# An eight-core audio tower: the scan's decays are written to PSUM, and the wave layer works on four waves at a time

### Which function is being tuned?

```python
def _L1_attn_ref(x, W_in, conv_w, conv_b, W_x, W_dt, b_dt, A_log, D, W_out, ln_g, ln_b):
    ...
    x_dbc = u_conv @ W_x
    B = x_dbc[..., :D_STATE]                    # D_STATE = 32
    C = x_dbc[..., D_STATE:2 * D_STATE]
    dt = x_dbc[..., 2 * D_STATE:]
    dt = jax.nn.softplus(dt @ W_dt + b_dt)
    A = -jnp.exp(A_log)
    dA = jnp.exp(dt[..., None] * A[None, None])
    dB = dt[..., None] * B[:, :, None, :]
    b = dB * u_conv[..., None]
    _, h = jax.lax.associative_scan(combine, (dA, b), axis=1)   # h[t] = dA[t] * h[t-1] + b[t]
    y = jnp.einsum('blds,bls->bld', h, C)
    ...

def _L2_ffn_ref(x, W, B_param, attn_cos, attn_sin, proj_cos_w, proj_sin_w):
    def _lookup_sin_cos(theta):                 # LUT_SIZE = 1024
        sin_t, cos_t = _lut_tables()
        idx = jnp.mod(jnp.round(theta * (LUT_SIZE / TWO_PI)), LUT_SIZE).astype(jnp.int32)
        return (sin_t[idx], cos_t[idx])
    wavelength = 1.0 + jnp.abs(W)
    theta = x[..., None, :] / wavelength + B_param
    sin_theta, cos_theta = _lookup_sin_cos(theta)
    cos_sum = jnp.sum(cos_theta * attn_cos, axis=-1)
    sin_sum = jnp.sum(sin_theta * attn_sin, axis=-1)
    out = jnp.einsum('bsn,dn->bsd', cos_sum, proj_cos_w) + jnp.einsum('bsn,dn->bsd', sin_sum, proj_sin_w)
    return jax.nn.silu(out)
```

### What was edited?

In the scan stage the decays no longer lie in three SBUF buffers but in two pairs of PSUM banks, and B and C have one bank each instead of three. TensorE's order changes with it: it writes the row of B three states ahead of the state whose products it sums, and the row of C of the next state just ahead of that sum. The zeros at the border between the two halves are set later, since PSUM is in use before.

In the wave stage one of 16 batches handles four waves. VectorE makes all four phases, rounds them once and masks them once. ScalarE takes the sine of the 1,468 indices, folds them with Abs (index minus half a turn), and takes the sine of the folded ones as the cosine. GpSimd has no work in the loop.

The scan stage:

```diff
@@ -989,7 +989,8 @@
 def selective_scan(nc, g):
 
     parts, states, conv = 2, 32, 4
-    B_BANKS, C_BANKS, Y_BANKS, DT_BANK, OUT_BANK, RING = (0, 1, 6), (2, 3, 7), (4, 5), 6, 7, 3
+    DECAY_BANKS, Y_BANKS, B_BANK, C_BANK, DT_BANK, OUT_BANK = (0, 2), (4, 5), 6, 7, 6, 7
+    RING = 3
     with ExitStack() as ctx:
         s = Stage(nc, ctx, "ssm")
         a_neg = s.sb("a_neg", [DIM, parts, states])
@@ -1001,7 +1002,8 @@
         bc_parts = [s.sb(f"bc_parts{n}", [96, FRAMES], BF16) for n in range(2)]
         bc_mid = [s.sb(f"bc_mid{n}", [96, FRAMES], BF16) for n in range(2)]
         bc_rest = [s.sb(f"bc_rest{n}", [96, FRAMES]) for n in range(2)]
-        d_a = [s.sb(f"d_a{p}", [DIM, parts, FRAMES]) for p in range(RING)]
+        d_a = [g.ps[:, bank:bank + 2, :].rearrange("p b c -> p (b c)")[:, 0:parts * FRAMES] for bank in DECAY_BANKS]
+        sides = len(d_a)
         b_lane = [s.sb(f"b_lane{p}", [DIM, FRAMES]) for p in range(RING)]
         h = [s.sb(f"h{p}", [DIM, parts, FRAMES]) for p in range(4)]
         hc = [s.sb(f"hc{p}", [DIM, parts, FRAMES]) for p in range(RING)]
@@ -1041,31 +1043,30 @@
                 ins.then_inc(x_ready, 1)
 
             def lanes_b(st):
-                wait_from(pe, b_copied, st - RING + 1)
-                nc.tensor.matmul(g.ps[:, B_BANKS[st % RING], 0:FRAMES], pick[:, st:st + 1].broadcast_to([96, DIM]),
+                wait_from(pe, b_copied, st)
+                nc.tensor.matmul(g.ps[:, B_BANK, 0:FRAMES], pick[:, st:st + 1].broadcast_to([96, DIM]),
                                  bc_parts[0][:, :], start=True, stop=True).then_inc(lane_b, 1)
 
             def lanes_c(st):
-                wait_from(pe, products_ready, st - RING + 1)
-                nc.tensor.matmul(g.ps[:, C_BANKS[st % RING], 0:FRAMES], pick[:, st:st + 1].broadcast_to([96, DIM]),
+                wait_from(pe, products_ready, st)
+                nc.tensor.matmul(g.ps[:, C_BANK, 0:FRAMES], pick[:, st:st + 1].broadcast_to([96, DIM]),
                                  bc_parts[1][:, :], start=True, stop=True).then_inc(lane_c, 1)
 
             pe.wait_ge(parts_ready, 1)
 
             pe.wait_ge(dt_row_read, 2)
             pe.wait_ge(c_copied, 1)
-            for st in range(RING + 1):
-                lanes_b(st)
+            lanes_b(0)
+            lanes_b(1)
             pe.wait_ge(c_parts_ready, 1)
-            for st in range(RING - 1):
-                lanes_c(st)
+            lanes_c(0)
+            lanes_b(2)
             for st in range(states):
-
-                if st + 2 < states:
-                    lanes_c(st + 2)
-                if st + 4 < states:
-                    lanes_b(st + 4)
+                if st + 3 < states:
+                    lanes_b(st + 3)
                 pe.wait_ge(products_ready, st + 1)
+                if st + 1 < states:
+                    lanes_c(st + 1)
                 for k in range(parts):
                     ins = nc.tensor.matmul(g.ps[:, Y_BANKS[k], 0:FRAMES], g.ident[:, :], hc[st % RING][:, k, :],
                                            start=(st == 0), stop=(st == states - 1))
@@ -1114,13 +1115,13 @@
             for st in range(states):
                 act.wait_ge(lane_b, st + 1)
                 wait_from(act, driven, st - RING + 1)
-                nc.scalar.copy(b_lane[st % RING][:, :], g.ps[:, B_BANKS[st % RING], 0:FRAMES]).then_inc(b_copied, 1)
+                nc.scalar.copy(b_lane[st % RING][:, :], g.ps[:, B_BANK, 0:FRAMES]).then_inc(b_copied, 1)
                 if st == 0:
                     act.wait_ge(dt_ready, 1)
                     act.wait_ge(starts_set, 1)
-                wait_from(act, scanned, st - RING + 1)
-                nc.scalar.activation(d_a[st % RING][:, 0, :], dt[:, 0, :], ACT.Exp, scale=a_neg[:, 0, st:st + 1])
-                nc.scalar.activation(d_a[st % RING][:, 1, 1:], dt[:, 1, 1:], ACT.Exp, scale=a_neg[:, 1, st:st + 1]
+                wait_from(act, scanned, st - sides + 1)
+                nc.scalar.activation(d_a[st % sides][:, 0:FRAMES], dt[:, 0, :], ACT.Exp, scale=a_neg[:, 0, st:st + 1])
+                nc.scalar.activation(d_a[st % sides][:, FRAMES + 1:], dt[:, 1, 1:], ACT.Exp, scale=a_neg[:, 1, st:st + 1]
                                      ).then_inc(decays_ready, 1)
 
             act.wait_ge(decays_ready, states)
@@ -1141,10 +1142,6 @@
         @block.vector
         def _(dve):
             done = Steps(dve, step)
-
-            for p in range(RING):
-                ins = nc.vector.memset(d_a[p][:, 1, 0:1], 0.0)
-            ins.then_inc(starts_set, 1)
             dve.wait_ge(g.ssm_loaded, 16 * 8)
             nc.vector.tensor_copy(pick[:, :], g.ssm_pick[:, :])
             norm.vector(dve)
@@ -1191,6 +1188,12 @@
             nc.vector.scalar_tensor_tensor(dt[:, :, :], u[:, :, :], 0.0, lnw[:, :, :], ALU.max, ALU.add).then_inc(dt_ready, 1)
             dve.wait_ge(dt_ready, 1)
             nc.vector.tensor_tensor(u[:, :, :], dt[:, :, :], uc[:, :, :], ALU.mult).then_inc(dt_ready, 1)
+
+            dve.wait_ge(c_copied, 1)
+            dve.wait_ge(proj_read, 2 * parts)
+            for p in range(sides):
+                ins = nc.vector.memset(d_a[p][:, FRAMES:FRAMES + 1], 0.0)
+            ins.then_inc(starts_set, 1)
             dve.wait_ge(c_left, 1)
             place_parts(nc.vector, done, bc_parts[1], bc_mid[1], bc_rest[1]).then_inc(c_parts_ready, 1)
 
@@ -1199,15 +1202,14 @@
                 dve.wait_ge(lane_c, st + 1)
                 wait_from(dve, summed, st - RING + 1)
                 nc.vector.tensor_tensor(hc[st % RING][:, :, :], h[st % 4][:, :, :],
-                                        g.ps[:, C_BANKS[st % RING], 0:FRAMES].unsqueeze(1).broadcast_to([DIM, parts, FRAMES]),
+                                        g.ps[:, C_BANK, 0:FRAMES].unsqueeze(1).broadcast_to([DIM, parts, FRAMES]),
                                         ALU.mult).then_inc(products_ready, 1)
 
             for st in range(states):
                 dve.wait_ge(driven, st + 1)
                 dve.wait_ge(decays_ready, st + 1)
                 flat = h[st % 4][:, :, :].rearrange("p k t -> p (k t)")
-                nc.vector.tensor_tensor_scan(flat, d_a[st % RING][:, :, :].rearrange("p k t -> p (k t)"), flat, 0.0, ALU.mult,
-                                             ALU.add).then_inc(scanned, 1)
+                nc.vector.tensor_tensor_scan(flat, d_a[st % sides], flat, 0.0, ALU.mult, ALU.add).then_inc(scanned, 1)
                 if st:
                     times_c(st - 1)
             times_c(states - 1)
```

The wave stage, cut:

```diff
@@ -1745,47 +1747,50 @@
...
-    rows = 32
-    halves, ring = waves // rows, 3
+    rows, pair = 32, 2
+    halves, batches = waves // rows, rows // pair
     SUM_BANK, OUT_BANK = 0, 1
+    T_RING, IDX_RING, FOLD_RING, WAV_RING = 2, 3, 2, 2
+    COS, SIN = 0, 1
+
...
-        t = [s.sb(f"t{p}", [DIM, halves, FRAMES]) for p in range(ring)]
-        idx = [s.sb(f"idx{p}", [DIM, 2, halves, FRAMES], I32) for p in range(ring)]
-        wav = [s.sb(f"wav{p}", [DIM, 2, halves, FRAMES]) for p in range(2)]
+        minus_pi, minus_half_pi, minus_half_turn = (s.sb(n, [DIM, 1]) for n in ("minus_pi", "minus_half_pi", "minus_half_turn"))
+        silu_first = s.sb("silu_first", [DIM, 1])
+        wide = [DIM, halves, pair, FRAMES]
+        t = [s.sb(f"t{p}", wide) for p in range(T_RING)]
+        idx = [s.sb(f"idx{p}", wide, I32) for p in range(IDX_RING)]
+        fold = [s.sb(f"fold{p}", wide) for p in range(FOLD_RING)]
+        wav = [s.sb(f"wav{p}", [DIM, 2, halves, pair, FRAMES]) for p in range(WAV_RING)]
...
-            for i in range(rows):
-                pe.wait_ge(wave_ready, i + 1)
-                for part in range(2):
-                    for half in range(halves):
-                        group = part * halves + half
-                        n = half * rows + i
-                        ins = nc.tensor.matmul(g.ps[group * rows:(group + 1) * rows, SUM_BANK, 0:FRAMES],
-                                               g.wave_pick[:, part, n * rows:(n + 1) * rows], wav[i % 2][:, part, half, :],
-                                               start=(i == 0), stop=(i == rows - 1))
+            for b in range(batches):
+                pe.wait_ge(wave_ready, b + 1)
+                for i in range(pair):
+                    for part in range(2):
+                        for half in range(halves):
+                            group, n = part * halves + half, wave_of(half, b, i)
+                            ins = nc.tensor.matmul(g.ps[group * rows:(group + 1) * rows, SUM_BANK, 0:FRAMES],
+                                                   g.wave_pick[:, part, n * rows:(n + 1) * rows],
+                                                   wav[b % WAV_RING][:, part, half, i, :], start=(b == 0 and i == 0),
+                                                   stop=(b == batches - 1 and i == pair - 1))
                 ins.then_inc(used, 1)
...
-            def make_phase(i):
-                if maker(i) != "scalar":
```

(138 more changed lines are left out.)

### What did one profiled run look like?

One profiled execution on the slowest core, in us unless ns is written; L12 is line 12 of the kernel. 1 busy time (PEld: TensorE's weight loads), 2 busy tenths in 40 slices (PEclk: granted clock), 3 DMA queues, 4 the chain that ended last, 5 costly groups with the idle time before them and its releaser, 6 DMA issues. The chain is left out here.

```text
span 758.9 us, 7632 instructions; the slowest of 8 cores (751.7 to 758.9 us)
## 1 busy us (share of the span) xinstructions
PE 579.4 (76%) x2298; PEld 325.4 (43%) x2298; DVE 577.3 (76%) x963; ACT 307.6 (41%) x682; POOL 361.0 (48%) x310
## 2 busy tenths in 40 slices
PE   5866778879678798972777789979996444558997
PEld 3433334434334365531333347866644000006786
DVE  7699999999999956469999964783514999982312
ACT  5266426335400006054554414422133556664532
POOL 6877757575555001016999921213001888860000
PEclk9879999998988699865788889995999555557999
DMA  4300000000000008300000000005100000000000
GB/s 115 114 0 0 0 1 0 0 1 0 0 1 0 0 1 238 116 1 1 0 0 1 0 0 2 1 1 150 74 1 0 1 0 1 1 0 1 1 1 10
DMA packets 8122, 15.90 MB, mean 21 GB/s; under 512 B 3889, under 2 KB 6674, under 8 KB 7314
## 3 DMA queue, kind: packets, MB, share of 16 engines
q1 hardware_dynamic: 8082, 15.42, 6.9%
HBM read 15.23 MB, written 0.19 MB: 20 GB/s over the span
## 5 line engine op out<-in xcount | busy, mean ns | idle before, releaser
L698 POOL TENSOR_TENSOR phz_state<-phz_u,phz_drive 128x736 f32<-128x736 f32 x64 | 101.4, 1618 | 42.3 <-DVE phz_u L765 39.2
L518 PE MATMUL ps<-phz_state,ident 128*128 128x368 f32 x256 | 110.1, 558 | 13.5 <-DVE phz_z L781 12.2
L801 DVE TENSOR_TENSOR_SCAN ps<-ps,phz_state 128x384 f32<-128x384 f32 x128 | 115.4, 947 | 0.1
L1137 POOL TENSOR_TENSOR ssm_h<-ssm_u,ssm_b_lane 128x734 f32<-128x734 f32 x32 | 91.5, 2898 | 6.7 <-DVE ssm_u L1193 6.2
L1786 PE MATMUL ps<-wave_wav,wave_pick 128*32 128x367 f32 x256 | 46.4, 820 | 53.0 <-ACT wave_wav L1816 52.9
L1070 PE MATMUL ps<-ssm_hc,ident 128*128 128x367 f32 x128 | 58.5, 590 | 27.6 <-DVE ssm_hc L1201 27.6
L1209 DVE TENSOR_TENSOR_SCAN ssm_h<-ssm_d_a,ssm_h 128x734 f32<-128x734 f32 x32 | 72.0, 2254 | 0.0
L518 PEld LDWEIGHTS ps<-phz_state,ident 128*128 128x128 f32 x256 | 49.8, 215 | 51.0 <-issue 27.3
L1816 ACT ACTIVATE wave_wav<-wave_idx,wave_minus_pi 128x1468 f32<-128x1468 int32 x32 | 48.5, 1519 | 38.4 <-DVE wave_idx L1894 36.2
L1832 POOL TENSOR_SCALAR wave_t<-normed,wave_w_t,wave_b_t 128x367 f32<-128x367 f32 x16 | 30.1, 1880 | 69.2 <-DVE normed L402 55.4
L772 DVE TENSOR_TENSOR phz_state<-ps,phz_turn 128x736 f32<-128x736 f32 x64 | 59.2, 924 | 2.2
(11 more groups left out here) (428 smaller groups left out, 1063.6 us busy)
## 6 DMA issues: line engine op xcount, KB each, us to landing
moe_w<-in_moe_w SPq DMA_DIRECT2D x4, 2048.0 KB
moe_w<-in_moe_w SPq DMA_DIRECT2D x2, 1024.0 KB, 7.1
phz_wk<-in_wk_w SPq DMA_DIRECT2D x1, 512.0 KB, 4.2
phz_wq<-in_wq_w SPq DMA_DIRECT2D x1, 512.0 KB, 5.8
moe_gamma<-in_moe_gamma SPq DMA_DIRECT2D x1, 512.0 KB
moe_b<-in_moe_b SPq DMA_DIRECT2D x1, 512.0 KB
tok_w<-in_tok_kernel SPq DMA_DIRECT2D x1, 256.0 KB, 3.6
ssm_w_in<-in_ssm_w_in SPq DMA_DIRECT2D x1, 256.0 KB, 2.5
```

The source lines that it names most:

```text
L518: ins = nc.tensor.matmul(g.ps[:, Z_BANK, 0:TILES * SPAN].rearrange("p (a c) -> p a c", c=SPAN), g.ident[:, :], state[h % 2][:, part, c, :, ...
L698: ins = nc.gpsimd.tensor_tensor(state[h % 2][:, :, c, :, TERMS:], u[h % 2][:, :, c * SPAN:(c + 1) * SPAN].unsqueeze(1).broadcast_to(shape) ...
L801: nc.vector.tensor_tensor_scan(g.ps[:, STATE_BANK + part, 0:SCANNED], decays(h), mine, 0.0, ALU.mult, ALU.add).then_inc(scanned, 1)
L1137: nc.gpsimd.tensor_tensor(h[st % 4][:, :, :], u[:, :, :], b_lane[st % RING][:, :].unsqueeze(1).broadcast_to([DIM, parts, FRAMES]), ALU.mul ...
```

### How long did it take before?

| what | before |
|---|---|
| time, median of 3 runs | 754.26 us |
| the profiled execution's own time, and its slowest core's span | 760.7 us, 758.9 us |
| span of the fastest core in it | 751.7 us |
| busy over the span: PE, DVE, ACT, POOL | 579.4, 577.3, 307.6, 361.0 us |
| busy from 350 to 445 us (scan): PE, DVE, ACT, POOL | 67.23, 94.97, 44.61, 89.70 us |
| granted TensorE clock there | 0.78 mean; 0.50 up to 360 us, 0.81 from 370 us |
| busy from 590 to 683 us (waves): PE, DVE, ACT, POOL | 45.75, 89.47, 57.52, 75.82 us |
| granted TensorE clock there | 0.50 |
| scan stage: GpSimd's multiply into `h` (128x734), mean of 32 | 2898 ns |
| scan stage: TensorE's work for one state, first matmul's start to last one's end | 2.2 us (380.56 to 382.73 us) |
| scan stage: table loads of ScalarE, each | 1283 ns, for Silu, Exp, Ln and Exp; none for the Abs between the first Exp and Ln |
| wave stage: VectorE's phase (128x367), mean of 32 | 579 ns |
| wave stage: the normalised input is there, the first Sin begins | 584.4 us, 590.1 us |
| wave stage: TensorE's last sum ends | 683.7 us |

### Did it help?

The kernel now needs 4.9% less time.

| what | before | after |
|---|---|---|
| time, median of 4 runs | 754.58 us (752.05 to 756.51) | 717.13 us (716.66 to 718.09) |
| ratio of the times | | 0.9509, 95% interval 0.9477 to 0.9541 |
| span of core 1 in the profiled execution | 753.4 us | 714.7 us |
| scan stage, core 1, start of dt times u to start of the first gated product | 343.4 to 444.6: 101.2 us | 344.2 to 428.7: 84.5 us |
| from there to the wave stage's normalised input, core 1 | 133.8 us | 132.6 us |

Core 1 is compared with core 1, since it is the slowest core of the profile after. The scan stage is 16.7 us shorter and the wave stage 21.4 us; 1.2 us come between them. These three are 39.3 us between two single executions, whose spans on this core differ by 38.7; the medians of the runs differ by 37.5.

A forecast was written before the change was run, and what follows sets the result against it. The prediction took both stages to be bound by VectorE, slowed there by GpSimd. From 754.3 us it took 16.5 for the scan stage and 21.5 for the wave stage, giving 716 us, between 710 and 725.

The forecast's parts named there:

- The scan stage, predicted 16.5 us less: Scan stage: decays in PSUM end the stretching of scan and multiply, 17.5 us less over 32 states, net 16.5.
- a state: Scan stage: one state takes 0.81 + 1.6 = 2.4 us instead of 2.95.
- The microsecond to be given back in the first states: Scan stage, first states: TensorE at clock 0.50 may bind, giving back 1 us.
- The wave stage, predicted 21.5 us less: Wave stage: GpSimd goes quiet, ScalarE becomes the limit, and the stage gets about 21.5 us shorter.
- VectorE needs 3.5 us for four waves: Wave stage: VectorE's four phases, a rounding and a mask at 0.91 cost about 3.5 us per batch.
- ScalarE becomes the limit with 4.45 us: Wave stage: three ScalarE instructions with one wait for its own Abs, 4.45 us per batch, 71 for 16.
- each of ScalarE's three instructions: Wave stage: each instruction of 1,468 elements takes 1.41 to 1.6 us.
- Abs caused no table load: Wave stage, strongest counter-case: Abs needs another table than Sin, loads cost 41 us, total 757 us; chance of slower 0.03.
- The first Sin: Wave stage start: the first Sin begins at about 588 us instead of 590.1.
- TensorE's last batch: Wave stage end: TensorE needs 2.9 us for the last batch instead of 1.5.

### Why was the prediction right?

The cause of both gains is the same: before the change VectorE and GpSimd held each other up at SBUF, and the change moves one operand of VectorE's scan away from SBUF in the one stage and takes GpSimd out of the loop in the other. With the scan's decays back in SBUF the changed kernel takes 741.9 us, and with nothing changed but GpSimd's work in the wave stage given to VectorE the kernel before takes 732.6. The kernel went from 754.58 to 717.13 us, against 716 predicted.

**The scan stage, predicted 16.5 us less.** The argument was that VectorE bounds the stage, that its scan is stretched from 1.67 to 2.2 us by GpSimd's multiply beside it, and that a scan with its decays in PSUM is not, as in the first layer. The scan came to 1.68 us, the multiply from 2.9 to 1.62, a state from 2.95 to 2.41 us (2.4 predicted). With the scan stage changed alone the kernel was 16.8 us faster. With all of the change but the decays put back into SBUF the scan was at 2.32 us in the mean and the kernel at 741.9 us instead of 717.1. That is the direct evidence for the place of the decays. These 24.8 us are more than the stage's gain, because with the decays in SBUF the single banks for B and C and TensorE's new order cost 7.6 us of their own (first to last scan 100.0 us with three SBUF buffers, 92.4 with the scan stage of before, both at a granted clock of 1.00). In the changed kernel they cost 1.3 us at most: GpSimd waited 31.8 us in all there, but VectorE stood idle for only 1.7, 1.3 of it behind GpSimd.

The Trainium skill ("SBUF — State Buffer", section "Who interferes with whom") says that a VectorE instruction with two inputs from SBUF contends with a GpSimd instruction that reads SBUF, and one with at most one such input, outside the two-port modes, does not. By that rule the scan with one operand in PSUM is free of GpSimd, and the runs agree: 1678 ns beside the multiply, against a median of 2222 ns with both operands in SBUF (both on core 1).

**The microsecond to be given back in the first states.** The prediction gave back 1 us because TensorE, at half clock in the first states, might bind. It did bind, by way of GpSimd. Two scans waited for GpSimd's `h`, 0.79 us at 357.89 and 0.17 at 360.55, 1.0 us together. GpSimd had stood 3.31 us waiting for the copied row of B, and ScalarE 3.11 us for TensorE to write that row. TensorE, at a granted clock of 0.50 (its lower level, 1.2 GHz) up to 357 us, wrote it behind four sums that took 2.65 us, where four take 1.40 at a clock of 1.00:

```profile
352.69 2.65 PE L1071 MATMUL ps<-ssm_hc,ident 128*128 128x367 f32 x4
...
355.14 0.51 PE L1047 MATMUL ps<-ssm_bc_parts,ssm_pick_bf 96*128 96x367 bf16 x1
...
355.69 0.47 ACT L1118 COPY ssm_b_lane<-ps 128x367 f32<-128x367 f32 x1 [3.11 <-PE ps L1047]
...
356.23 1.62 POOL L1138 TENSOR_TENSOR ssm_h<-ssm_u,ssm_b_lane 128x734 f32<-128x734 f32 x1 [3.31 <-ACT ssm_b_lane L1118]
...
357.89 1.69 DVE L1212 TENSOR_TENSOR_SCAN ssm_h<-ps,ssm_h 128x734 f32<-128x734 f32 x1 [0.79 <-POOL ssm_h L1138]
```

All eight cores show this wait, with 0.79 or 0.80 us. That it would be gone at full clock is an estimate from these rows: the 1.25 us that the four sums lose are more than 0.79, and no run had full clock there.

**A loss beside it that the prediction left out.** From dt times u to the first scan it takes 3.5 us instead of 2.9, so 0.6 us are lost at the start as well. ScalarE loads Exp's table there, and the load has to wait for the zeros at the border, which are now written after dt times u; before, it ran while ScalarE was waiting anyway.

```profile
345.17 0.06 DVE L1195 MEMSET ps<- 128x1 f32 x2
...
345.31 1.28 ACT L1123 ACT_TABLE_LOAD   x1 [6.73 <-DVE ps L1195]
346.61 0.57 ACT L1123 ACTIVATE ps<-ssm_dt,ssm_a_neg 128x367 f32<-128x367 f32 x1
```

**The wave stage, predicted 21.5 us less.** The prediction said that GpSimd goes quiet, VectorE needs 3.5 us for four waves, and ScalarE becomes the limit with 4.45 us. ScalarE took 4.38 us, VectorE's work ends before it, and the stage became 21.4 us shorter; changed alone it made the kernel 20.2 us faster. The prediction priced each of ScalarE's three instructions at 1.41 to 1.6 us; the rows it named give 1.47 to 1.59 (half of 2.93 and of 3.18), but the steps measured after the change are 1.41 us from Sin to Abs, 1.54 from Abs to Sin and 1.43 to the next Sin. Abs caused no table load: Sin, Abs and Sin follow each other within 4.38 us, and one load takes 1.28. The rule of the Trainium skill ("ScalarE: Activation LUTs", section "Table sets: the hidden batching unit") that abs is in every set holds in this trace.

**One step of it missed.** The first Sin was to start 2 us sooner, at 588 instead of 590.1 us. From the normalised input (start of its last instruction) to the first Sin it took 5.6 us instead of 6.3, so 0.7 us sooner and not 2. The load of Sin's table, 1.28 us, was left out of the sum: before, ScalarE made phases first and the table was loaded during a wait; now Sin is its first work in the loop, and the load stands behind the wait for the indices. Smaller terms made up for it: 0.07 us less per batch is 1.1 us over 16, and TensorE's last batch took 2.67 us and not 2.9.

**What the prediction did not see.** It counted the wave stage's gain for the change as written. With GpSimd's work in that stage simply given to VectorE, two waves at a time and without folding, the kernel takes 732.6 us, and with the changed wave stage alone 733.2. The batches of four and the folding, which halves VectorE's masking, move the limit from VectorE (4.61 us for four waves) to ScalarE (4.38) and bring no gain in time. What they save in the loop is lost at its two ends: from the first Sin to the end of the last, ScalarE takes 70.1 us instead of 71.8, but the first Sin comes 0.6 us later behind its table load (5.6 us after the normalised input instead of 4.9), and TensorE's last sums end 2.7 us after the last Sin instead of 1.5. Taking GpSimd out is enough for the whole gain, though GpSimd did 80 us of work there; whether batches and folding would gain with GpSimd left in was not tried. That work cost VectorE more in waiting than it costs VectorE to do itself.

### What carries over to other kernels?

Where VectorE bounds a loop, compare the shortest and the median duration of its instructions. If GpSimd works beside it and they differ, the time is in the waiting for each other, and work given to GpSimd may cost VectorE more than doing it. Either put one operand of VectorE's instruction into PSUM, or take GpSimd out, and time that step alone before adding more. When a wait moves, look where the table load of ScalarE lands: it can come out of its hiding place.

### What did the runs show of the hardware?

- A scan over 734 elements takes 1678 ns with its first operand in PSUM and 1673 with both in SBUF and GpSimd quiet. PSUM is no slower here.
- Single-source instructions of VectorE from SBUF to SBUF are held up too. In the kernel before, a rounding of 734 elements took 0.53 us beside GpSimd's phase, which took the delay itself (1.93 us instead of 1.11), and 1.66 beside GpSimd's rounding. After the change the copy of a few rows for C took 1.69 us instead of 0.25: GpSimd's first multiply had begun 0.03 us ahead of it. Before, the next instruction, a cast, took the same blow (1.64 us instead of 0.34), so that this costs nothing more:

```profile
345.24 1.61 POOL L1138 TENSOR_TENSOR ssm_h<-ssm_u,ssm_b_lane 128x734 f32<-128x734 f32 x1 [6.24 <-DVE ssm_u L1190]
345.27 1.69 DVE L831 COPY ssm_bc_parts<-ssm_bc_mid 32x367 bf16<-32x367 bf16 x1
```

- ScalarE's Exp is a little faster when it writes to PSUM: 579 ns for 367 elements against 606 into SBUF, on the same core.
- The same scan stage ran at a mean TensorE clock of 0.81 on all cores in one execution of the kernel before, and at 1.00 in an execution with only the later wave stage changed, in the same 92.4 us. With the decays in SBUF and the new order of TensorE it took 100.0 us at 1.00 and 101.0 to 101.4 at 0.78 to 0.84. What sets the clock was not tried.
